# Routed experts in 39 tiles of 256 rows; high parts of the weights on ScalarE, low parts on GpSimd, in four half buffers

**Trace summary.** How to read it: one execution, slowest core, us unless ns; L and a number is a source line. 1 busy time by engine, 2 the same in 40 slices (tenths; PEclk the granted TensorE clock), 3 DMA queues, 4 the chain that set the end, 5 groups by cost and what they waited for, 6 DMA issues and landing times. The chain is left out here.

```text
span 4650.5 us, 65472 instructions
## 1 busy us (share of the span) xinstructions
PE 4020.8 (86%) x20890; PEld 3001.3 (65%) x20890; DVE 3363.6 (72%) x8843; ACT 1881.3 (40%) x4065; POOL 3147.4 (68%) x3640
## 2 busy tenths in 40 slices
PE   4788898888888888888888888888867999999998
PEld 2566565656566565666666565656546888888887
DVE  2577777878777787878777787877745576777767
ACT  3244544535444453535444453544312233333332
POOL 1676766776767677676767677677737667777662
PEclk7699998999989898999989899999868999999999
DMA  4222222232222222322222323232223233333332
GB/s 172 92 80 88 86 83 91 79 98 84 93 85 90 79 95 81 93 87 92 85 89 78 96 78 99 77 100 84 88 83 116 91 122 108 111 120 116 122 94 83
DMA packets 187029, 440.71 MB, mean 95 GB/s; under 512 B 84072, under 2 KB 92648, under 8 KB 176368
## 3 DMA queue, kind: packets, MB, share of 16 engines
q1 hardware_dynamic: 180592, 420.40, 28.0%
q0 software_dynamic: 6144, 16.79, 1.1%
HBM read 394.15 MB, written 42.99 MB: 94 GB/s over the span
## 5 line engine op out<-in xcount | busy, mean ns | idle before, releaser
L639 PE MATMUL bank<-wo,ident 128*128 128x256 f32 x2398 | 745.5, 430 | 33.0 <-DVE XQ L847 32.9
L1442 DVE TENSOR_TENSOR e_hs<-e_g,e_hs 128x512 fp32r<-128x512 f32 x248 | 504.3, 2033 | 170.4 <-ACT e_hs L1326 170.4
L639 PEld LDWEIGHTS bank<-wo,ident 128*128 128x128 f32 x2398 | 468.1, 212 | 141.7 <-DVE XQ L847 50.3
L288 POOL TENSOR_TENSOR R<-R 128x128 f32<-128x128 f32 x128 | 84.1, 657 | 659.8 <-ACT R L423 659.8
L1203 POOL TENSOR_TENSOR e_w<-e_raw,e_one 128x2048 fp32r<-128x2048 f32 x75 | 295.2, 3937 | 254.8 <-PE dn L1283 247.6
L919 DVE SCALAR_TENSOR_TENSOR acc<-bank,taps,acc 128x256 f32<-128x256 f32 x768 | 369.6, 481 | 117.5 <-ACT acc L459 96.5
L454 ACT COPY uT<-bank 128x256 f32<-128x256 f32 x512 | 189.8, 371 | 610.8 <-PE bank L625 610.3
L625 PE MATMUL bank<-ident,UF 128*128 128x128 f32 x1024 | 225.8, 306 | 226.6 <-DVE UF L894 222.4
L1326 ACT CAST e_hs<-e_g 128x512 fp32r<-128x512 f32 x248 | 154.0, 621 | 628.5 <-DVE e_g L1440 628.5
L1264 PE MATMUL up<-e_xs,e_w 128*128 128x512 f32 x992 | 393.8, 397 | 13.4 <-issue 11.7
L633 PE MATMUL bank<-Gx,uT 128*128 128x64 f32 x1536 | 276.1, 307 | 143.5 <-ACT uT L454 136.0
(11 more groups left out here) (221 smaller groups left out, 10792.4 us busy)
## 6 DMA issues: line engine op xcount, KB each, us to landing
Gk<-gram_d SPq DMA_DIRECT2D x128, 1024.0 KB, 6.8
Gq<-gram_d SPq DMA_DIRECT2D x128, 1024.0 KB, 9.0
e_raw<-in_w SPq DMA_DIRECT2D x75, 1024.0 KB, 4.9
e_xr<-xg_d SPq DMA_DIRECT2D x23, 512.0 KB, 5.7
yg_d<-e_ys SPq DMA_DIRECT2D x23, 512.0 KB, 6.5
xg_d<-PN SPq DMA_DIRECT2D x15, 768.0 KB, 10.0
xT<-in_xT SPq DMA_DIRECT2D x17, 256.0 KB, 6.2
xt<-in_x SPq DMA_DIRECT2D x16, 256.0 KB, 6.3
```

What stands on the lines that cost most here:

```text
L639: mm(bank[1][:, 256:512], ident[:, :], wo[:, 0, :], start=True, stop=True)
L1442: tt(hs[:, f % 3, 1, :], g[:, f % 2, :], hs[:, f % 3, 0, :].bitcast(F32), ALU.subtract).then_inc(lo_in, 1)
```

**Old kernel.**

| what | value |
|---|---|
| time before, median of three runs | 4663.3 us (4653.86 to 4663.92) |
| profiled execution | 4652.21 us, span 4650.5 us |
| PE busy over the span | 4020.8 us (86%) |
| DVE (VectorE) | 3363.6 us (72%) |
| POOL (GpSimd) | 3147.4 us (68%) |
| ACT (ScalarE) | 1881.3 us (40%) |

**Reference program.**

```python
# T = 4096 tokens, D = 256, F = 1024, E = 8 experts, NS = 8 shared ones, K = 2
logits = flat @ gate_W.T
probs = jax.nn.softmax(logits, axis=-1)
top_v, top_i = jax.lax.top_k(probs, K)
gates = jnp.zeros((T, e)).at[jnp.arange(T)[:, None], top_i].set(top_v)
g = jax.nn.silu(jnp.einsum('td,edf->etf', flat, w1_e))
u = jnp.einsum('td,edf->etf', flat, w3_e)
out_e = jnp.einsum('etf,efd->etd', g * u, w2_e)
routed = jnp.einsum('te,etd->td', gates, out_e)
gs = jax.nn.silu(jnp.einsum('bsd,ndf->nbsf', h, w1_s))
us = jnp.einsum('bsd,ndf->nbsf', h, w3_s)
shared = jnp.einsum('nbsf,nfd->bsd', gs * us, w2_s) / NS
out = 0.5 * shared + 0.5 * routed
x = layernorm(x + out)
```

**Change tried.** Routed tiles have 256 rows, and there are 39 of them (NR), so the list has 9,984 rows where it had 11,776. The shared tiles keep 512. A routed tile's up matmuls have 256 columns, and it has half of the down matmuls; each tile still loads and splits all of its expert's weights. The raw weights come in halves of 512 KB in four buffers. ScalarE makes the high part of a half after its cast in blocks 0, 1, 2, 3, 4 and 6 of the tile before, and GpSimd makes only the low part. The output copy out of PSUM is one instruction where it was two.

```diff
 SUB = TT // P
 ET = 512
+RT = 256
+RS = RT // P
+NL = T // RT
+HW = DC * FF // 2
...
-NR = (2 * T - E) // ET + E
+NR = (2 * T - E) // RT + E
...
-XG = NR * ET // P
+XG = NR * RT // P
...
-        raw = [sb(f"e_raw_{j}", [P, DC * FF]) for j in range(2)]
+        raw = [sb(f"e_raw_{j}", [P, HW]) for j in range(4)]
...
+        HIGH_AT = (0, 1, 2, 3, 4, 6)
...
         def routed_tiles(eng, body):
             with eng.Fori(0, NR // 2) as i:
-                body(i * 2 + 1, 1)
-                body(i * 2 + 2, 0)
-            body(NR, 1)
+                body(i * 2 + 1, 1, RT)
+                body(i * 2 + 2, 0, RT)
+            body(NR, 1, ET)
...
             def load_w(k, j, e):
-                m = 3 * k + j
-                if m >= 2:
-                    sp.wait_ge(split, m - 1)
-                sp.dma_start(raw[m % 2][:, :], io[("w1", "w3", "w2")[j]][:, ds(e, 1), :, :].rearrange("p o c f -> p (o c f)")).then_inc(raw_in[m % 2], 16)
+                for h in (2 * j, 2 * j + 1):
+                    m = 6 * k + h
+                    if m >= 4:
+                        sp.wait_ge(split, m - 3)
+                    w = io[("w1", "w3", "w2")[j]]
+                    half = w.shape[2] // 2
+                    sp.dma_start(raw[m % 4][:, :], w[:, ds(e, 1), h % 2 * half:(h % 2 + 1) * half, :].rearrange("p o c f -> p (o c f)")).then_inc(raw_in[m % 4], 16)
...
-            for k in range(E):
-                pool.memset(limit[:, k:k + 1], float(k * ET)).then_inc(set_in, 1)
-            pool.wait_ge(set_in, 6 + E)
+            for k in range(NL):
+                pool.memset(limit[:, k:k + 1], float(k * RT)).then_inc(set_in, 1)
+            pool.wait_ge(set_in, 6 + NL)
...
             def split_w(k, i, j):
-                m = 3 * k + j
                 w = (w1, w3, w2)[j][i]
-                b = (3 * i + j) % 2
-                pool.wait_ge(raw_in[b], (3 * k + (j - b)) * 8 + 16)
-                pool.tensor_tensor(w[:, 0, :], raw[b][:, :], one[:, :].to_broadcast([P, DC * FF]), ALU.mult).then_inc(w_hi, 1)
-                pool.wait_ge(w_hi, m + 1)
-                pool.tensor_tensor(w[:, 1, :], raw[b][:, :], w[:, 0, :].bitcast(F32), ALU.subtract).then_inc(split, 1)
+                for h in (2 * j, 2 * j + 1):
+                    b = (2 * i + h) % 4
+                    cols = slice(h % 2 * HW, (h % 2 + 1) * HW)
+                    pool.wait_ge(raw_in[b], 24 * k + 4 * (h - b) + 16)
+                    pool.wait_ge(w_hi, 6 * k + h + 1)
+                    pool.tensor_tensor(w[:, 1, cols], raw[b][:, :], w[:, 0, cols].bitcast(F32), ALU.subtract).then_inc(split, 1)
...
+            def tile(n, b, k, i, following=None, width=ET):
                 def up(f):
                     pe.wait_ge(h_in, n * FB + f - 1 + 2)
                     for w, ps, done in ((w1[i], up1[f % 2], gate_ps), (w3[i], up3[f % 2], up_ps)):
                         for c in range(DC):
                             cols = slice(c * FF + f * P, c * FF + f * P + P)
-                            pe.matmul(ps[:, :], w[:, 0, cols], xs[b][:, 0, c, :], start=c == 0, stop=False)
-                            pe.matmul(ps[:, :], w[:, 0, cols], xs[b][:, 1, c, :], start=False, stop=False)
-                            m = pe.matmul(ps[:, :], w[:, 1, cols], xs[b][:, 0, c, :], start=False, stop=c == DC - 1)
+                            x_hi_, x_lo_ = xs[b][:, 0, c, 0:width], xs[b][:, 1, c, 0:width]
+                            pe.matmul(ps[:, 0:width], w[:, 0, cols], x_hi_, start=c == 0, stop=False)
+                            pe.matmul(ps[:, 0:width], w[:, 0, cols], x_lo_, start=False, stop=False)
+                            m = pe.matmul(ps[:, 0:width], w[:, 1, cols], x_hi_, start=False, stop=c == DC - 1)
...
-                        pe.wait_ge(split, k * 3 + 3)
+                        pe.wait_ge(split, k * 6 + 6)
...
-                    for q in range(ES):
+                    for q in range(width // P):
...
-                pe.wait_ge(split, k * 3 + 2)
+                pe.wait_ge(split, k * 6 + 4)
...
+            def high(k, i, h):
+                b = (2 * i + h) % 4
+                act.wait_ge(raw_in[b], 24 * k + 4 * (h - b) + 16)
+                act.copy((w1, w3, w2)[h // 2][i][:, 0, h % 2 * HW:(h % 2 + 1) * HW], raw[b][:, :]).then_inc(w_hi, 1)
+
+            def tile(n, b, following=ET, roots=False, weights=None, width=ET):
                 m = n * FB
                 for f in range(FB):
                     act.wait_ge(gate_ps, m + f + 1)
                     act.wait_ge(lo_in, m + f - 1 + 2)
-                    act.activation(g[:, f % 2, :], up1[f % 2][:, :], ACT.Silu).then_inc(gate_in, 1)
+                    act.activation(g[:, f % 2, 0:width], up1[f % 2][:, 0:width], ACT.Silu).then_inc(gate_in, 1)
                     act.wait_ge(h_in, m + f + 1 + 2)
                     act.wait_ge(down_ps, m + (f - 2 if f >= 3 else 0) + 1)
-                    act.copy(hs[:, f % 3, 0, :], g[:, f % 2, :]).then_inc(hi_in, 1)
+                    act.copy(hs[:, f % 3, 0, 0:width], g[:, f % 2, 0:width]).then_inc(hi_in, 1)
                     if f == 5 and following:
-                        turn(n + 1, 1 - b)
+                        turn(n + 1, 1 - b, following)
+                    if weights and f in HIGH_AT:
+                        if f == 0:
+                            act.wait_ge(down_ps, n * FB + 1)
+                        high(*weights, HIGH_AT.index(f))
...
+            for h in range(4):
+                high(0, 0, h)
             turn(0, 0)
-            for n in range(NSH):
+            for h in range(4, 6):
+                high(0, 0, h)
+            for n in range(NSH - 1):
                 tile(n, n % 2)
-
-            def body(k, i):
+            act.wait_ge(scattered, 2 * RC * 16)
+            act.wait_ge(summed, 2)
+            tile(NSH - 1, (NSH - 1) % 2, RT, weights=(1, 1))
+
+            def body(k, i, next_width):
                 n = k + (NSH - 1)
-                tile(n, 1 - i)
+                tile(n, 1 - i, next_width, weights=(k + 1, 1 - i), width=RT)
                 act.wait_ge(down_ps, n * FB + FB + 1)
                 act.wait_ge(stored[i], k * 8 + 8 * i)
-                for h in range(2):
-                    act.copy(ys[i][:, 2 * h:2 * h + 2, :], dn[h][:, :, :]).then_inc(copied, 1)
+                act.copy(ys[i][:, 0:RS, :], dn[0][:, :, :]).then_inc(copied, 2)
...
-                    tt(g[:, f % 2, :], g[:, f % 2, :], up3[f % 2][:, :], ALU.mult).then_inc(h_in, 1)
+                    gate = g[:, f % 2, 0:width]
+                    tt(gate, gate, up3[f % 2][:, 0:width], ALU.mult).then_inc(h_in, 1)
                     dve.wait_ge(hi_in, m + f + 1)
-                    tt(hs[:, f % 3, 1, :], g[:, f % 2, :], hs[:, f % 3, 0, :].bitcast(F32), ALU.subtract).then_inc(lo_in, 1)
+                    tt(hs[:, f % 3, 1, 0:width], gate, hs[:, f % 3, 0, 0:width].bitcast(F32), ALU.subtract).then_inc(lo_in, 1)
                     if f == 5 and following:
```

More of the change, by code:

```diff
@@ L1062, in experts @@
         tri, ones, lower = scratch(P), scratch(P), scratch(E, E)
-        count, limit = scratch(NR + 1), scratch(E)
+        count, limit = scratch(NR + 1), scratch(NL)
         chosen, run_a, run_b = scratch(RC, E), scratch(PAD + RC, E), scratch(PAD + RC, E)
@@ L1066, in experts @@
         per, tiles_of, base, ends, start_of = (scratch(E) for _ in range(5))
-        fits, before, passed = scratch(E, E), scratch(E, E), scratch(NR + 1, E)
+        fits, before, passed = scratch(E, NL), scratch(E, E), scratch(NR + 1, E)
         low, high = scratch(RC), scratch(RC)
@@ L1078, in experts @@
         rank_ps = dn[1][:, 0, 0:2 * E].rearrange("p (a e) -> p a e", a=2)
-        raw_in = [sem(f"e_raw_in{j}") for j in range(2)]
+        raw_in = [sem(f"e_raw_in{j}") for j in range(4)]
         xr_in = [sem(f"e_xr_in{j}") for j in range(2)]
@@ L1120, in rows_of @@
             def rows_of(n):
+                q = RS
                 if n < NSH or n >= LAST:
+                    q = ES
                     r = ES * (n if n < NSH else n - NR)
@@ L1125, in rows_of @@
                     i = n - NSH
-                    source = dram["xg"][i * ET:(i + 1) * ET, :].rearrange("(p q) d -> p q d", q=ES)
+                    source = dram["xg"][i * RT:(i + 1) * RT, :].rearrange("(p q) d -> p q d", q=RS)
                 if n >= 2:
@@ L1131, in rows_of @@
                         sp.wait_ge(xT_ps, 2 * (n - 1))
-                sp.dma_start(xr[n % 2][:, :, :], source).then_inc(xr_in[n % 2], 16)
+                sp.dma_start(xr[n % 2][:, 0:q, :], source).then_inc(xr_in[n % 2], 16)
             def load_w(k, j, e):
-                m = 3 * k + j
-                if m >= 2:
-                    sp.wait_ge(split, m - 1)
-                sp.dma_start(raw[m % 2][:, :], io[("w1", "w3", "w2")[j]][:, ds(e, 1), :, :].rearrange("p o c f -> p (o c f)")).then_inc(raw_in[m % 2], 16)
+                for h in (2 * j, 2 * j + 1):
[5 more added lines that the diff above has]
```

(86 more changed lines are left out.)

**Outcome.** The edit cost 1.9% of the run time.

The kernel with the change takes 4747.18 us (median of three runs, 4742.44 to 4754.05) where it took 4663.3 us; the ratio is 1.0188, with a 95% interval of 1.016 to 1.0216. The profiled execution took 4754.05 us.

The account below looks back on a forecast made before the run. TensorE bound the old kernel (835 us for 23 tiles); after the change three engines near 17 to 20 us block one another. At 20 us, 39 tiles make 780 us, 55 less: 4606 us, range 4545 to 4672.

Parts of the forecast that it names:

- one of six blocks with a copy: Routed tile on ScalarE: a block with a weight copy is serial silu, multiply, cast and copy, about 2.3 us; without it 1.3.
- TensorE's part of the sum: Routed tiles: 96 up and 48 down matmuls plus 4 transposes, about 17.7 us; 39 tiles make 690 us, giving back 145.
- the weights' fixed work would eat most of it: Routed stage: most of TensorE's 145 us will not arrive, as weights are still split per tile and tiles are half as long.
- ScalarE sum of 18 to 20 us: Routed tile on ScalarE: blocks with and without a copy, the turn, output copy and edge gap take 18 to 20 us.
- the engines' blocking of one another: Routed tile: three engines near 17 to 20 us block one another; taken as 20 us a tile, 780 us for 39.
- GpSimd's own sum: Routed tile on GpSimd: six low halves take about 15 us; eight alternating VectorE subtractions of about 0.4 us bring about 17.
- where the result is awaited: Gap at the routed tile's edge, counted within ScalarE's 18 to 20 us; given no size of its own.
- The rival that was named: Routed tile: subtractions wait for GpSimd halves and delay multiplies; 22.5 us a tile, stage 878, kernel 4706 us; slower has 0.15.
- with a bubble at the edge of the tile: The slower case's edge term, beside six blocks of 2.9 us and two of 2.1, within 22.5 us a tile.
- A chance of 0.15 for slower: Whole kernel: slower by over 0.2% 0.15, within 0.2% 0.08, faster by over 0.2% 0.77.
- the 55 us of the sum: Routed stage: 39 tiles at 20 us make 780 us against 835 before, 55 us less.

**Why the prediction was wrong.**

**The main cause.** A routed tile of 256 rows takes 23.76 us. It had to take less than 21.3 us to gain, since 23 tiles of 36.2 us took 833 us before; the prediction took 20. 39 x 3.76 is 147 us, and 4606 us plus that is 4753 us, beside 4747 measured. What makes the tile long is where the last piece of the next tile's weights is prepared. They come in six halves: ScalarE makes the high part of a half, and GpSimd then makes its low part by a long subtraction. ScalarE makes the sixth high part in block 6 of the blocks 0 to 7, so GpSimd's subtraction for it is under way when VectorE wants to make the tile's last low part of the hidden values. VectorE is held for 1.0 us (1.44 us recorded, 0.42 when free), TensorE idles 0.92 and then 2.23 us before its last two down blocks, and at 11 of 12 such edges its granted clock then falls to 0.50 (1.2 GHz), mostly for about 3 us, while it does the next tile's first up block, for which the other engines wait. With this one copy moved to block 7 and all the work kept, the tile takes 20.42 us and the kernel 4615 us, 45 us faster than before the change instead of 84 us slower.

**How the 3.3 us between the two divide.** With TensorE kept busy by useless transposes at the edge, so that only the clock was mended, the tile lost 1.37 us and the kernel 54 us. With GpSimd's sixth half made to wait for the last subtraction, a tile at full clock took 21.36 us (from the cast of block 6 to the next tile's, 4103.45 to 4124.81 us), another 1.0 us. The remaining 0.9 us is ScalarE's copy, out of the way of block 7's silu: with the copy moved, the beat before the last cast is 1.25 us where it was 2.18, while the edge, from a tile's last cast to the next one's first, takes 3.8 us in both kernels at full clock. This last part is no hold; the prediction had it in its sum, as one of six blocks with a copy.

**TensorE's part of the sum was right.** The prediction put 17.7 us of matmuls into a tile of 256 rows, 690 us in all, from 0.12 us a matmul. The traces show 0.12 us wherever the clock is full, so at that clock TensorE's own work did shrink by about 145 us.

**That the weights' fixed work would eat most of it was right too.** A tile of half the rows still needs six halves of 1024 columns. With GpSimd's halves cut to 64 columns, a subtraction took 425 ns and the tile 18.9 us, near ScalarE's chain of 2.2 us for a block with a copy, which the prediction had at 2.3; its ScalarE sum of 18 to 20 us holds where nobody is held. With the full halves, the middle of the tile beats at 2.55 us, GpSimd's 2.35 us and the handover.

**The step that failed is what the engines' blocking of one another costs, at the tile's edge above all.** The prediction saw that GpSimd's long instructions hold VectorE's subtraction, but added this to GpSimd's own sum alone (15 us to 17), beside ScalarE's 18 to 20, and took 20 us for all, about 1 us over the 18.9 that the tile takes without the holds. The holds and what follows from them cost 4.9 us. Half of it lies in the blocks, 17.5 us from a tile's first cast to its last where it took 15.05 with GpSimd's halves cut, and half at the edge. The prediction gave the edge a gap "where the result is awaited", inside ScalarE's sum; it measured 6.09 us in the tile looked at, from its last cast to the first of the next, against 3.83 us with GpSimd's halves cut. It did not ask which half would be running when the last subtraction came. The holds in the blocks alone left a gain (20.42 us a tile with a clean edge and the copy moved); the edge as it was turned it into a loss.

**The clock was not in the sum at all.** The prediction priced every matmul at the full rate; in the kernel before, TensorE was busy 96% of the time at a granted clock of 1.00. Once a change makes TensorE wait, that reading no longer holds. In the changed kernel itself an edge took 4.84 us where the clock stayed at 1.00, and 5.48 to 6.62 us where it fell. The Trainium skill, "TensorE: Matmul & The Clock Gate", section "What's actually happening", says that activity releases a throttle which is otherwise the default; the trace agrees, with 0.50 behind idle times of 0.92 and 2.23 us and 1.00 when transposes filled part of them.

**The rival that was named came close, in part by luck.** The prediction's way to the slower side was subtractions held by GpSimd "with a bubble at the edge of the tile", at 22.5 us a tile and 4706 us. That is the mechanism, without the clock; with TensorE's clock mended the kernel took 4693 us and 22.4 us a tile. But it had 21.6 us in the blocks, six of 2.9 us and two of 2.1, and 0.9 us for the bubble. The blocks measured 2.2 to 2.55 us (3.19 with the turn), and the edge took some 6 us: two errors that partly cancel. A chance of 0.15 for slower was far too small for a sum in which three engines stood within 3 us of each other and waited for each other in turn. (A slip of no weight: 4663 us less the 55 us of the sum is 4608 us, not 4606.)

**VectorE and GpSimd.** The Trainium skill, "SBUF — State Buffer", section "SBUF: two separate sides", calls the port pair that the two share an exclusive lock held for a whole instruction, which a VectorE operation with two SBUF inputs needs. The traces agree: VectorE's low-part subtraction (L1469), with both inputs in SBUF, goes from 0.42 to up to 1.77 us beside a running half, while its multiply (L1467), with one input in PSUM, stays at 0.40 to 0.42.

**What the change consists of.** The new division of the splitting (with its half buffers) alone, with tiles of 512 rows, takes 4612 us, 47 us faster than before: TensorE is then busy for 300 of 300 us and the tile goes from 36.2 to 34.5 us. The smaller tiles without it, with GpSimd making both parts, take 4884 us in a single run, 26.9 us a tile. So the division gains and the tile size, as placed in this change, loses; with the sixth half in the better place the two sizes come out level, 4615 and 4612 us, since 39 x 20.42 us and 23 x 34.5 us are both about 795 us. What stays open is whether any placement lets the small tile win: nothing beyond block 7 was tried.

**What to carry to other kernels.**

When a tile is made smaller, list what it pays once per tile whatever its rows (weights split, output copied, pipeline drained at the edge), and see which engine holds which at each step, at the edge above all, where nothing is left to hide a hold. Add a hold to the chain of the engine that is held and of those that wait for it, not only to the sum of the engine that holds. If the sum puts several engines close together, as here at 17 to 20 us, expect the tile to take longer than the longest of them, and move one long instruction out of the last block before judging the idea. And a forecast that makes TensorE wait where it did not must price the matmuls behind the wait at the lower clock as well.

**What the runs showed of the hardware.**

- Useless work made the kernel faster: 14 transposes of 128 columns in each routed tile, in time in which TensorE idled, took it from 4747 to 4693 us, because the granted clock stayed at 1.00.
- The fall of the clock is not decided by the length of the waits just before it alone. In one run (GpSimd's sixth half made to wait), two edges with the same waits (0.91 and 1.22 us) went one at 1.00 and one at 0.50, 3.83 and 5.31 us long, and the clock fell at 6 of 13 such edges. In the changed kernel, with waits of 0.91 and 2.22 us, it fell at 11 of 12.
- A subtraction of VectorE got its turn between two instructions of GpSimd that were issued back to back: five low halves took 12.57 us, 2.51 us each where one alone takes 2.35 us, and VectorE's subtractions ended 2.54 us apart in the same time.
